# A two-layer decoder on one core: turns written out instead of looped, and filler matmuls placed elsewhere on TensorE

**Profile.** One profiled execution on the slowest core, in us unless ns is written; L12 is line 12 of the kernel. 1 busy time (PEld: TensorE's weight loads), 2 busy tenths in 40 slices (PEclk: granted clock), 3 DMA queues, 4 the chain that ended last, 5 costly groups with the idle time before them and its releaser, 6 DMA issues.

```text
span 4207.4 us, 54545 instructions
## 1 busy us (share of the span) xinstructions
PE 3260.9 (78%) x19407; PEld 2169.5 (52%) x19594; DVE 2212.6 (53%) x5041; ACT 1569.0 (37%) x2496; POOL 457.2 (11%) x793
## 2 busy tenths in 40 slices
PE   4348878788887878788788878878888888788876
PEld 4225555555555555555555555555555555555544
DVE  0335555555555545555564555556555565545552
ACT  0224334443343343334344343433443344343431
POOL 1001111111111110111111011111011111100100
PEclk9668999998898988888998888889888899888886
DMA  5200000000000000000000000000000000000000
GB/s 165 57 23 8 4 17 3 17 4 11 7 4 17 4 17 4 10 8 4 17 4 17 4 10 8 4 17 4 17 4 10 8 4 17 4 17 4 3 4 3
DMA packets 62059, 58.87 MB, mean 14 GB/s; under 512 B 16054, under 2 KB 58203, under 8 KB 61691
## 3 DMA queue, kind: packets, MB, share of 16 engines
q1 hardware_dynamic: 59516, 45.65, 3.7%
q0 software_dynamic: 2176, 8.39, 0.7%
HBM read 41.43 MB, written 12.59 MB: 13 GB/s over the span
## 4 chain that ended last, share of the span: by engine, by line
issue 46%; PE 22%; DVE 16%; ACT 7%; POOL 4%; DVEq 0%; POOLq 0%; DMA 0%; SPq 0%; ACTq 0%
PE PS L1147 5%; DVE arena L1852 3%; PE PS L1469 2%; POOL rstd L738 2%; PE PS L1167 2%; DVE MX L1917 2%; POOL arena L770 2%; PE PS L1352 1%; PE PS L1141 1%; ACT L852 1%; PE PS L1500 1%; ACT arena L1033 1%; PE PS L1384 1%; PE PS L1445 1%; DVE arena L1861 1%
## 5 line engine op out<-in xcount | busy, mean ns | idle before, releaser
L738 POOL TENSOR_TENSOR rstd<-rstd,mhalf 128x2 f32<-128x2 f32 x224 | 168.4, 752 | 2481.9 <-DVE rstd L1678 2481.9
L1469 PE MATMUL PS<-arena,KX 32*128 32x256 f32 x2048 | 379.4, 499 | 59.3 <-ACT arena L1033 49.3
L1033 ACT ACTIVATE arena<-PS 128x1024 f32<-128x1024 f32 x256 | 261.3, 1021 | 439.7 <-PE PS L1469 437.5
L1167 PE MATMUL PS<-wgT,identb 128*128 128x512 bf16 x1023 | 327.2, 441 | 14.3 <-issue 7.8
L1917 DVE TENSOR_REDUCE MX<-PS 128x8 f32<-128x2048 f32 x128 | 293.4, 2292 | 67.3 <-PE PS L1445 64.2
L1469 PEld LDWEIGHTS PS<-arena,KX 32*128 32x128 f32 x2048 | 224.6, 234 | 188.6 <-issue 103.4
L864 ACT ACTIVATE xT<-PS 128x512 f32<-128x512 f32 x160 | 96.0, 600 | 537.3 <-PE PS L1141 537.3
L1147 PE MATMUL PS<-xT,inW 128*128 128x256 f32 x1024 | 241.8, 391 | 35.6 <-ACT xT L959 35.6
L1748 DVE SCALAR_TENSOR_TENSOR arena<-PS,arena 128x384 f32<-128x384 f32 x256 | 130.3, 550 | 238.7 <-PE PS L1255 238.7
L1807 DVE TENSOR_TENSOR arena<-arena,PS 128x1024 f32<-128x1024 f32 x64 | 78.2, 1221 | 325.0 <-ACT arena L936 325.0
L852 ACT ACT_TABLE_LOAD x190 | 243.8, 1283 | 3.3
(11 more groups left out here) (269 smaller groups left out, 6357.6 us busy)
## 6 DMA issues: line engine op xcount, KB each, us to landing
xall<-in_x POOLq DMA_DIRECT2D x8, 1024.0 KB, 6.7
xin<-in_x SPq DMA_DIRECT2D x32, 256.0 KB
cin<-in_ctx SPq DMA_DIRECT2D x32, 256.0 KB, 2.7
out_dram<-Y SPq DMA_DIRECT2D x32, 256.0 KB, 2.2
keys_d<-keysS SPq DMA_DIRECT2D x1, 2048.0 KB
vals_d<-valsT SPq DMA_DIRECT2D x32, 64.0 KB
keys<-keys_d SPq DMA_DIRECT2D x32, 64.0 KB
vals<-vals_d SPq DMA_DIRECT2D x32, 64.0 KB
```

Of the source, the lines that this page charges most:

```text
L738: G.tensor_tensor(rstd[s][:], rstd[s][:], mhalf[:, 0:TB], ALU.pow).then_inc(ln_rstd[s], 1)
L1033: A.activation(PT[s][p % PTN].rearrange("p u t n -> p (u t n)"), bank(s, 2, 2), ACT.Exp, scale=XD ** -0.5).then_inc(pt_made, 1)
L1167: T.matmul(bank(s, k), identb[:], wgT[:, 0, 0:512], start=True, stop=True)
L1469: last = T.matmul(bank(s, 2 + v)[:, sb_ * S:(sb_ + 1) * S], KX[s][rows(j), c, toks(sb_)], QX[s][rows(j), c, :], start=True, stop=True)
```

**Old kernel.**

| | us |
|---|---|
| time, median of 3 | 4179.37 (4154.66 to 4187.40) |
| the profiled execution's own time | 4209.33 |
| its span in the trace | 4207.4 |
| TensorE (PE) busy, 78% | 3260.9 |
| weight loads (PEld) busy, 52% | 2169.5 |
| VectorE (DVE) busy, 53% | 2212.6 |
| ScalarE (ACT) busy, 37% | 1569.0 |
| GpSimd (POOL) busy, 11% | 457.2 |

**Reference program.**

```python
x = ln(x + pooled_attention(x))              # 16 heads of 64, keys from chunk means
x = ln(x + mlstm(x, ctx, ctx))               # 8 heads of 32, exponential gates, cumulative decay
x = ln(x + bitlinear_ffn(x))                 # ternary weights, activations rounded to 8 bits, silu(gate) * up
x = ln(x + state_space(x))                   # conv of 4 taps, silu, softplus, clip, scan over 16 states, out projection
x = ln(x + cross_attention(x, ctx, mask))    # 16 heads of 16
x = ln(x + x @ sign(W).T)
```

**Modification.** The loop over turns is written out by the program generator on all five engines, so every wait is against a constant. The link counters start from the same value each turn, and the record of ScalarE's loaded table is cleared once ahead of the loop rather than by the loop's head. On TensorE the gate projections (`gates`) go ahead of `scan` with its branch, the two fillers before `scan` go and four stand behind it, `gates_turned_` goes ahead of the three fillers that stood before it, two fillers are put before `heads_turned`, one is taken away behind it, and two are put between `maxima_turned` and `shifted(b, n, 0)`. Counted in the code, a half turn had 38 filler matmuls and has 43.

```diff
@@ sync, gpsimd, scalar, tensor, vector: the loop over turns
-            with sp.Fori(0, LAST) as i:
+            for i in range(LAST):
...
-            with g.Fori(0, LAST) as i:
+            for i in range(LAST):
...
-            table[0] = None
-            with act.Fori(0, LAST) as i:
-                here[0], first = i, count[0]
+            first, table[0] = count[0], None
+            for i in range(LAST):
+                here[0], count[0] = i, first
...
-            with pe.Fori(0, LAST) as i:
+            for i in range(LAST):
...
-            with dve.Fori(0, LAST) as i:
-                here[0], first = i, count[0]
+            first = count[0]
+            for i in range(LAST):
+                here[0], count[0] = i, first
@@ tensor: half(a, m, b, n)
                 x1_turned_(a, m)
                 mixed(b, n)
-                busy(a, 1, 2)
+                gates(a, m)
                 scan(b, n)
-                gates(a, m)
+                busy(a, 0, 1)
+                busy(a, 0, 3)
                 scan_out(b, n)
+                gates_turned_(a, m)
                 busy(a, 0, 3)
-                gates_turned_(a, m)
                 cast(a, m, 0)
...
                 head_values(a, m, 3)
+                busy(a, 0, 2)
                 heads_turned(a, m)
-                busy(a, 2, 4)
+                busy(a, 2, 3)
                 scores_of(b, n, 3)
                 busy(a, 2, 4)
                 maxima_turned(b, n)
+                busy(a, 2, 2)
                 shifted(b, n, 0)
```

**Outcome.** Run time went down by 5.0%.

The changed kernel took 3968.68 us as the median of 4 runs (3966.24 to 3977.12), against 4179.2 us before: a ratio of 0.9499, 95% interval 0.9454 to 0.9544. That is 210 us less; 89 were forecast.

The account below looks back on a forecast made before the run. A half turn was taken as paced by a chain through TensorE, VectorE and ScalarE; loops 49, gate projections 25 and fillers 15 us sum to 89 off 4179, so 4090 us, range 4020 to 4145.

Parts of the forecast that it names:

- The loops, forecast at 49 us: At the top of each turn VectorE stands still before the convolution; fifteen turns at 3.3 us give about 49 us.
- constant waits by themselves bring nothing: Last full half turn already has constant waits and lasts 118.9 us, against 119.6 in the loop with a jump inside.
- the 1.5 us of lowered clock behind each jump: TensorE's eight matmuls after the convolution wait take 3.40 us, 1.94 without the jump; part of 1.5 us comes on top.
- the other two terms: Gate projections moved ahead of the branch, 25 us, and fillers going from 38 to 43 a half turn, 15 us.
- The gate projections ahead of the branch, forecast at 25 us: On TensorE, starting them about 1.3 us earlier starts the serial gate scans earlier; 0.8 us kept over 31 half turns.
- The fillers, forecast at 15 us: New fillers just ahead of the low-clock stretch behind the maxima save 0.5 us a half turn; held fully, several times that.
- 0.8 of the move's 1.3 us: Gate projections start about 1.3 us earlier; 0.8 us kept because four fillers now stand before the output projection.
- The strongest way to the other side: Written-out code reaches engines late, or extra fillers delay shifted scores and lower the clock elsewhere: 4251 us; slower 0.04.

**Why the prediction was right about the direction and wrong about the size.**

The change took 210 us where 89 were forecast. The main cause is the hardware loops together with TensorE's order around the branch: with the loops written out alone the kernel took 4056.7 us, 122 us less than 4179.2. Added to that, the early stretch of the new order (the gate projections ahead of the branch, fillers behind it, the turned gates earlier) gave 59 us (3997.7), the late stretch (three more fillers, around the turning of the heads and behind that of the maxima) 30 (4027.0), and both 88 (3968.7).

**The loops, forecast at 49 us, measured 122.** The forecast priced the jump where it stood, 3.3 us of VectorE at the top of each turn, and that price was right: 45.7 us there became 0 (over 14 jumps, not the 15 of the sum). The step that failed is what lies beyond that place: everything else that the loops do was put at nothing, by "constant waits by themselves bring nothing", and even the 1.5 us of lowered clock behind each jump, which was named, stayed out of the sum (21 us over 14 jumps, if all of it counts). With the loops alone written out, VectorE also waited 26.5 us less for the gate projections, 40.8 less for the decayed scores and 28.9 less for the feed-forward product. With a jump only once in five turns, and waits still on register values, the kernel took 4104.5 us, so most of it went with the jumps; 12 to 35 us are left for the register values, less than the kernel before varies by from run to run.

The Trainium skill, "Runtime: NRT & Kernel Launch", section Instruction fetch mechanics, says that the instruction store is refilled in order in blocks of 16 KiB and that a taken branch to a place outside the fetched blocks stalls for a fetch. The trace agrees in the main: there are 3.26 us of "issue" at each jump, and instruction transfers of 3.65 MB in 223 packets, 16.4 KB each. A second queue moves 144 of 8.2 KB, not 16 KiB, and at all 14 jumps one of these starts 0.05 to 0.09 us before VectorE's idle time begins. The branch in `scan`, which jumps over the long scan, shows the same. With the gate projections behind it, TensorE stood idle ahead of them in 29 of 31 half turns of the kernel before, in 8 with the loops written out, in 12 with five turns a loop and in 11 with only the early stretch of the change put back. In each of these 60 half turns a 16.4 KB transfer began 2.3 to 2.9 us before the gate projections, in 7 of the other 64.

So the loops' cost at the branch is idle time of 35.8 us over the half turns, which became 9.6 with the turns written out, and VectorE's wait for the gate projections fell with it (76.9 to 50.4 us). It goes with the place in the code: a loop of one turn repeats two places, which nearly always stalled, and with five turns a loop the stalls all lay at five of ten places. With the new order inside the loops none of 31 half turns stalled, and in the changed kernel 6 did. Which places stall looks like chance of the layout; no run moved the code by itself.

**"Constant waits by themselves bring nothing" was read from one half turn.** The last half turn before, with constants, took 118.9 us and one inside the loop 119.6; but the mean over 31 half turns was 121.6, and they ran from 116.2 to 126.4. The turn that was read in detail, 116.4 and 119.6 us, was the shortest of the 15. The jump was priced over all 14 places, but the other two terms were sized on this turn, so losses that come and go with the clock were in part missing: from the end of the gate scans to the first decayed scores its granted clock was 1.00, and 0.75 on average over the 31 half turns.

**The gate projections ahead of the branch, forecast at 25 us, measured 31.** With the move alone (and the two fillers ahead of the branch gone) the changed kernel took 3996.4 us, against 4027.0 with the old order there. The mechanism was right: VectorE's wait for the gates fell from 55.4 to 25.7 us. In the looped kernel, where that wait was 76.9, the move may be worth more; no run has it there alone.

**The fillers, forecast at 15 us, measured 57.** The late stretch was expected to hold the clock behind the maxima; it gave 29 us (3997.7 without it, 3968.7 with it), by the wait for the feed-forward product (293.4 to 269.1 us); this term was mis-sized by half. The other 28 us (3996.4 to 3968.7) come from the four fillers behind the branch and the earlier turned gates, which the forecast had counted only as a delay: for them it kept 0.8 of the move's 1.3 us. They hold the clock: without them the mean granted clock from the end of the gate scans to the first decayed scores was 0.899 over the 31 half turns, with them 0.998. It is not the branch's idle stretch that they fill. Without them 12 half turns fell to a clock of 0.56 to 0.76, and none of these had an idle stretch at the branch; the four that had one ran at 1.00.

The Trainium skill, "TensorE: Matmul & The Clock Gate", section What's actually happening, says that the slow clock is the default and activity lifts it. The trace agrees: the same eight matmuls behind the convolution took 3.40 us after an idle stretch of 3.03 us, at a granted clock of 0.55, and 1.94 us without one, at 1.00.

**The strongest way to the other side, code that arrives late, did not come about.** Written out, the kernel moved less code, 3.13 MB on the queue of 16.4 KB packets against 3.65, and it stalls at the branch less often than the kernel before, though in 6 half turns it still does.

What stays open is how the loops cost VectorE's other waits (40.8 and 28.9 us), which of the gain at the branch would survive another layout of the code, and the share of the register values.

**What to carry to other kernels.**

Price a loop or a branch over many repeats: take the mean pace from the first and last start of a row that comes once a half turn, and compare it with the turn that is read in detail. A hardware loop can cost more than the gap at its jump: here 122 us against 45.7, in part because a data-dependent branch inside it stalled at the same two places of the code every turn. Look at what a branch leaves in every repeat, since a small change of the code can move it. Put the work that other engines wait for ahead of a data-dependent branch, and try filler matmuls where the granted clock falls behind it.

**What the runs showed of the hardware.**

The jump of a hardware loop cost VectorE 3.26 us each time (45.7 us over 14), and 3.4 us at the two left with five turns a loop. A branch over a long body left TensorE idle for 0.2 to 2.1 us ahead of the gate projections in 60 of 124 half turns of four kernels, and which ones went with the place in the code; in all 60 an instruction transfer of 16.4 KB began 2.3 to 2.9 us before the next matmul. More filler matmuls (1333 weight loads of them against 1178) came with less TensorE busy time, 3111 against 3261 us, at a mean granted clock of 0.914 against 0.869, to which the written-out loops and the order add their part.
